# Layer norm: the variance by a full 128x128 matrix product, root and reciprocal on whole chunks

**Profile.** One profiled execution on the slowest core, in us unless ns is written; L12 is line 12 of the kernel. 1 busy time (PEld: TensorE's weight loads), 2 busy tenths in 40 slices (PEclk: granted clock), 3 DMA queues, 4 the chain that ended last, 5 costly groups with the idle time before them and its releaser, 6 DMA issues. The chain is left out here.

```text
span 2908.4 us, 51191 instructions
## 1 busy us (share of the span) xinstructions
PE 2242.6 (77%) x18608; PEld 1455.5 (50%) x18608; DVE 1866.2 (64%) x3027; ACT 1337.1 (46%) x3123; POOL 1220.8 (42%) x1109
## 2 busy tenths in 40 slices
PE   5776888879688878658787787888487778767886
PEld 4665455553456553512222222288365557655764
DVE  4997777743677743477777777334267645428993
ACT  1111688852688863215555555665012357411211
POOL 2663566620466630113333331403424610629990
PEclk8998999989899989858988968889688999868997
DMA  1001200000000000202121121132300222200000
GB/s 38 1 1 37 68 2 2 2 9 1 33 2 2 2 9 0 73 11 70 35 61 42 34 60 24 59 88 75 93 1 14 77 69 68 72 20 1 1 1 30
DMA packets 88083, 93.54 MB, mean 32 GB/s; under 512 B 14204, under 2 KB 69663, under 8 KB 86815
## 3 DMA queue, kind: packets, MB, share of 16 engines
q1 hardware_dynamic: 59038, 63.30, 7.3%
q0 software_dynamic: 8192, 16.79, 2.0%
q10 hardware_dynamic: 20608, 10.23, 1.2%
HBM read 51.48 MB, written 38.40 MB: 31 GB/s over the span
## 5 line engine op out<-in xcount | busy, mean ns | idle before, releaser
L535 ACT ACTIVATE a_pr<-a_st 128x512 f32<-128x512 f32 (+1 forms) x512 | 267.1, 576 | 240.2 <-PE a_st L423 238.5
L662 DVE TENSOR_REDUCE a_tops<-a_ab 128x8 f32<-128x1024 f32 (+1 forms) x240 | 262.4, 1147 | 132.7 <-PE a_ab L322 129.3
L873 PE MATMUL a_ct_ps<-a_ident,a_pv 128*128 128x128 f32 x2048 | 256.8, 286 | 83.9 <-DVE a_pv L999 83.9
L873 PEld LDWEIGHTS a_ct_ps<-a_ident,a_pv 128*128 128x128 f32 x2048 | 245.1, 200 | 113.6 <-DVE a_pv L999 112.3
L2325 ACT ACTIVATE f0w_ex<-f0w_sv_ps,f0w_shift,f0w_rnorm 128x128 f32<-128x128 f32 x512 | 228.8, 467 | 70.4 <-DVE f0w_shift L2475 70.4
L322 PE MATMUL a_ab<-a_kx,a_qx 48*128 48x128 bf16 (+3 forms) x1152 | 161.1, 312 | 103.3 <-DVE a_tops L662 54.4
L423 PE MATMUL a_st<-a_qx,a_kx 51*128 51x512 bf16 (+3 forms) x768 | 204.7, 370 | 2.9 <-ACT a_pr L535 1.5
L2400 POOL TENSOR_TENSOR f0w_rnorm<-f0w_clipped,f0w_minus_half 128x16 f32<-128x16 f32 x64 | 188.2, 2941 | 22.6 <-DVE f0w_clipped L2435 22.3
L606 POOL TENSOR_SCALAR_AFFINE_SELECT a_pr<-a_pr 128x512 f32<-128x512 f32 x128 | 81.6, 637 | 276.1 <-ACT a_pr L535 182.0
L2407 POOL TENSOR_TENSOR f0w_ex<-f0w_ex,f0w_inv 128x512 f32<-128x512 f32 x128 | 133.2, 1041 | 115.1 <-DVE f0w_inv L2484 115.1
L1412 PE MATMUL f_h_ps<-f_xT,f_wc 128*128 128x128 f32 x1248 | 172.0, 283 | 4.1 <-DVE f_xT L1507 4.1
(11 more groups left out here) (362 smaller groups left out, 5533.5 us busy)
## 6 DMA issues: line engine op xcount, KB each, us to landing
a_stacked<-a_part SPq DMA_DIRECT2D x48, 256.0 KB
f_xin<-slots_x SPq DMA_DIRECT2D x36, 256.0 KB, 2.9
slots_y<-f_y ACTq DMA_DIRECT2D x36, 256.0 KB, 2.4
a_kx<-a_stacked SPq DMA_DIRECT2D x32, 192.0 KB, 3.6
a_qx<-a_stacked SPq DMA_DIRECT2D x32, 192.0 KB, 4.5
slots_x<-f0w_zeros SPq DMA_DIRECT2D x1, 3520.0 KB, 14.3
f1r_hall<-in_f_wall SPq DMA_DIRECT2D x1, 3088.0 KB, 10.0
f2r_hall<-in_f_wall SPq DMA_DIRECT2D x1, 3088.0 KB, 11.9
```

Source lines behind the costliest of these rows:

```text
L535: nc.scalar.activation(pr[:, i % PRS, e, at:CH], st[:, n % STB, 0:CH - at], ACT.Exp, scale=SCALE8).then_inc(exp_done, 1)
L662: nc.vector.tensor_reduce(out, ab[:, sl, :, 0:cols].rearrange("p j (a n) -> p j a n", n=P), AX.X, ALU.max).then_inc(ab_read["dve"], 1)
L873: mm = nc.tensor.matmul(ct_ps[:, 0:P], pv[:, i % 2, g].rearrange("p h d -> p (h d)"), ident[:], start=g == 0, stop=g == HEADS - 1)
```

**Timings so far.**

- median of 3 runs: 2912.21 us (2911.2 to 2918.76)
- profiled execution, time and span: 2910.12 us, 2908.4 us
- PE (TensorE matmul) busy: 2242.6 us, 77%
- DVE (VectorE) busy: 1866.2 us, 64%
- ACT (ScalarE) busy: 1337.1 us, 46%
- POOL (GpSimd) busy: 1220.8 us, 42%
- mean granted TensorE clock: 0.889

**Task.**

```python
def _layernorm(x, axis=-1, eps=1e-05):
    m = jnp.mean(x, axis=axis, keepdims=True)
    v = jnp.var(x, axis=axis, keepdims=True)
    return (x - m) / jnp.sqrt(v + eps)

# in _layer of _L0_ffn_ref, which is called twice (DEPTH = 2)
h = shift_token(x)
mu = h.mean(-1, keepdims=True)
var = h.var(-1, keepdims=True)
h = (h - mu) / jnp.sqrt(var + 1e-05) * lg + lb
...
xn = _layernorm(x, axis=-1)
x = x + _L0_attn_ref(xn, ...) + _L0_ffn_ref(xn, ...)
xn = _layernorm(x, axis=-1)
x = x + _L1_attn_ref(xn, ...) + _L1_ffn_ref(xn, ...)
xn = _layernorm(x, axis=-1)
x = x + _L2_attn_ref(xn, ...) + _L2_ffn_ref(xn, ...)
xn = _layernorm(x, axis=-1)
x = x + _L3_attn_ref(xn, ...) + _L3_ffn_ref(xn, ...)
```

**Patch.** The vector of averages becomes a full 128 x 128 matrix, all entries 1/128. It is now the stationary operand and the squares of a chunk the moving one, so one product of 512 columns leaves the variance of each token in all 128 partitions. The root and the reciprocal work on 128 x 512 instead of 128 x 4. The four spreading products and the copy of the centred chunk are gone: the last multiplication reads the centred chunk from PSUM, where it now has five buffers instead of three, and the reciprocals from SBUF.

```diff
@@ -83,16 +83,14 @@
 def layernorm(nc, name, src, dst, tables, gain=None, shift=None):
 
     centre, average, eps_col, ident = tables
-    CB = CH // P
+    CR = 5
     with ExitStack() as ctx:
         s = Scope(nc, ctx, name)
-        sq = s.sb("sq", [P, 2, CH])
-        std, rstd = s.sb("std", [P, NCH, CB]), s.sb("rstd", [P, NCH, CB])
-        cen_ps, var_ps, bc_ps = s.ps("cen_ps", [P, 3, CH]), s.ps("var_ps", [P, 2, CH]), s.ps("bc_ps", [P, 2, CH])
+        sq, std, rstd = s.sb("sq", [P, 2, CH]), s.sb("std", [P, 2, CH]), s.sb("rstd", [P, 2, CH])
+        cen_ps, var_ps = s.ps("cen_ps", [P, CR, CH]), s.ps("var_ps", [P, 2, CH])
         warmed = s.sem("warmed")
-        centred, kept, squared, collected = s.sem("centred"), s.sem("kept"), s.sem("squared"), s.sem("collected")
-        rooted, inverted, spread_out, scaled, shifted = (s.sem("rooted"), s.sem("inverted"), s.sem("spread_out"),
-                                                         s.sem("scaled"), s.sem("shifted"))
+        centred, squared, collected = s.sem("centred"), s.sem("squared"), s.sem("collected")
+        rooted, inverted, scaled, shifted = s.sem("rooted"), s.sem("inverted"), s.sem("scaled"), s.sem("shifted")
 
         def chunk(t, n):
             return t[:, n * CH:n * CH + CH]
@@ -101,86 +99,71 @@
             @block.tensor
             def _(pe):
                 def centring(n):
-                    if n >= 3:
-                        pe.wait_ge(kept, n - 2)
-                        pe.wait_ge(squared, n - 2)
-                    nc.tensor.matmul(cen_ps[:, n % 3], centre[:], chunk(src, n), start=True, stop=True).then_inc(centred, 1)
+                    if n >= CR:
+                        pe.wait_ge(scaled, n - CR + 1)
+                    nc.tensor.matmul(cen_ps[:, n % CR], centre[:], chunk(src, n), start=True, stop=True).then_inc(centred, 1)
 
                 def variance(n):
                     pe.wait_ge(squared, n + 1)
                     if n >= 2:
                         pe.wait_ge(rooted, n - 1)
-                    for j in range(CB):
-                        mm = nc.tensor.matmul(var_ps[:, n % 2, j:j + 1], sq[:, n % 2, j * P:j * P + P], average[:],
-                                              start=True, stop=True)
-                    mm.then_inc(collected, 1)
-
-                def spread(n):
-                    pe.wait_ge(inverted, n + 1)
-                    if n >= 2:
-                        pe.wait_ge(scaled, n - 1)
-                    for j in range(CB):
-                        mm = nc.tensor.matmul(bc_ps[:, n % 2, j * P:j * P + P],
-                                              rstd[:, n, j:j + 1].broadcast_to([P, P]), ident[:], start=True, stop=True)
-                    mm.then_inc(spread_out, 1)
+                    nc.tensor.matmul(var_ps[:, n % 2], average[:], sq[:, n % 2], start=True, stop=True).then_inc(collected, 1)
 
                 centring(0)
                 centring(1)
-                for n in range(NCH + 1):
+                for n in range(NCH):
                     if n + 2 < NCH:
                         centring(n + 2)
-                    if n < NCH:
-                        variance(n)
-                    if n >= 1:
-                        spread(n - 1)
+                    variance(n)
 
             @block.scalar
             def _(act):
-                nc.scalar.activation(std[:, 0, 0:1], eps_col[:], ACT.Sqrt).then_inc(warmed, 1)
-                act.wait_ge(warmed, 1)
-                for n in range(NCH):
+                def square(n):
                     act.wait_ge(centred, n + 1)
                     if n >= 2:
                         act.wait_ge(collected, n - 1)
-                    nc.scalar.activation(sq[:, n % 2], cen_ps[:, n % 3], ACT.Square).then_inc(squared, 1)
+                    nc.scalar.activation(sq[:, n % 2], cen_ps[:, n % CR], ACT.Square).then_inc(squared, 1)
+
+                def root(n):
                     act.wait_ge(collected, n + 1)
-                    nc.scalar.activation(std[:, n], var_ps[:, n % 2, 0:CB], ACT.Sqrt, bias=eps_col[:]).then_inc(rooted, 1)
-                    if gain is not None and n >= 2:
-                        act.wait_ge(scaled, n - 1)
-                        nc.scalar.activation(chunk(dst, n - 2), chunk(dst, n - 2), ACT.Identity, bias=shift
-                                             ).then_inc(shifted, 1)
-                if gain is not None:
-                    for n in range(NCH - 2, NCH):
-                        act.wait_ge(scaled, n + 1)
-                        nc.scalar.activation(chunk(dst, n), chunk(dst, n), ACT.Identity, bias=shift).then_inc(shifted, 1)
+                    if n >= 2:
+                        act.wait_ge(inverted, n - 1)
+                    nc.scalar.activation(std[:, n % 2], var_ps[:, n % 2], ACT.Sqrt, bias=eps_col[:]).then_inc(rooted, 1)
+
+                def move(n):
+                    act.wait_ge(scaled, n + 1)
+                    nc.scalar.activation(chunk(dst, n), chunk(dst, n), ACT.Identity, bias=shift).then_inc(shifted, 1)
+
+                nc.scalar.activation(std[:, 0, 0:1], eps_col[:], ACT.Sqrt).then_inc(warmed, 1)
+                act.wait_ge(warmed, 1)
+                for n in range(NCH + 3):
+                    if n < NCH:
+                        square(n)
+                    if 1 <= n <= NCH:
+                        root(n - 1)
+                    if gain is not None and n >= 3:
+                        move(n - 3)
 
             @block.vector
             def _(dve):
-                def keep(n):
-                    dve.wait_ge(squared, n + 1)
-                    nc.vector.tensor_copy(chunk(dst, n), cen_ps[:, n % 3]).then_inc(kept, 1)
-
                 def invert(n):
                     dve.wait_ge(rooted, n + 1)
-                    nc.vector.reciprocal(rstd[:, n], std[:, n]).then_inc(inverted, 1)
+                    if n >= 2:
+                        dve.wait_ge(scaled, n - 1)
+                    nc.vector.reciprocal(rstd[:, n % 2], std[:, n % 2]).then_inc(inverted, 1)
 
                 def scale(n):
-                    dve.wait_ge(spread_out, n + 1)
-                    dve.wait_ge(kept, n + 1)
+                    dve.wait_ge(inverted, n + 1)
                     if gain is None:
-                        ins = nc.vector.tensor_tensor(chunk(dst, n), chunk(dst, n), bc_ps[:, n % 2], ALU.mult)
+                        ins = nc.vector.tensor_tensor(chunk(dst, n), cen_ps[:, n % CR], rstd[:, n % 2], ALU.mult)
                     else:
-                        ins = nc.vector.scalar_tensor_tensor(out=chunk(dst, n), in0=chunk(dst, n), scalar=gain,
-                                                             in1=bc_ps[:, n % 2], op0=ALU.mult, op1=ALU.mult)
+                        ins = nc.vector.scalar_tensor_tensor(out=chunk(dst, n), in0=cen_ps[:, n % CR], scalar=gain,
+                                                             in1=rstd[:, n % 2], op0=ALU.mult, op1=ALU.mult)
                     ins.then_inc(scaled, 1)
 
-                for n in range(NCH + 1):
-                    if n < NCH:
-                        keep(n)
-                    if n < NCH:
-                        invert(n)
-                    if n >= 1:
-                        scale(n - 1)
+                for n in range(NCH):
+                    invert(n)
+                    scale(n)
 
 
 def narrow_attention(nc, name, w, c, xn, res, norm, routed, hall, wall):
@@ -2646,7 +2629,7 @@
         s = Scope(nc, ctx, "all")
         x = s.sb("x", [P, TOK])
         xn = s.sb("xn", [P, TOK])
-        centre, average = s.sb("centre", [P, P]), s.sb("average", [P, 1])
+        centre, average = s.sb("centre", [P, P]), s.sb("average", [P, P])
         eps_col, ident = s.sb("eps_col", [P, 1]), s.sb("ident", [P, P])
         norm_tables = centre, average, eps_col, ident
 
@@ -2707,7 +2690,7 @@
     f = np.float32
     c = {}
     c["centre"] = np.eye(P, dtype=f) - f(1.0 / P)
-    c["average"] = np.full((P, 1), 1.0 / P, f)
+    c["average"] = np.full((P, P), 1.0 / P, f)
     c["eps_col"] = np.full((P, 1), EPS, f)
     c["ident"] = np.eye(P, dtype=f)
     c["identb"] = np.eye(P).astype(bf)
```

**Forecast.** The prediction took VectorE, at about 4.0 us a chunk, to bound each norm. Four norms losing 14.6 us and two with gain losing 13.7 us sum to 86 us, giving 2998 us, range 2984 to 3010 us.

**Effect.** Run time went up by 2.9%.

| | before | after |
|---|---|---|
| median | 2912.18 us (2908.82 to 2924.56, 6 runs) | 3000.42 us (2990.48 to 3002.86, 6 runs) |
| ratio, 95% interval | | 1.0294 (1.0272 to 1.0316) |
| span of the profiled execution | 2908.4 us | 2995.4 us |
| DVE busy | 1866.2 us | 1983.9 us |
| PE busy | 2242.6 us | 2218.8 us |

A forecast was written before the change was run, and what follows sets the result against it.

The forecast's parts named there:

- The main mechanism: In each norm, VectorE's reciprocal of 512 elements plus the multiplication needs about 4.0 us a chunk and becomes the limit.
- the other side: Wide reciprocal costs only 0.69 us; TensorE limits at 2.1 us a chunk; about 2897 us; chance of faster 0.03.
- The price of the reciprocal: On VectorE in each norm: 6.25 ns an element over 0.15 us, so 3.35 us for 512 elements.
- the ring of the three engines: Norm before the change: no engine full, each chunk waits on TensorE, ScalarE and VectorE in turn, 2.2 us a chunk.
- The period of a chunk: VectorE in a norm after the change: reciprocal 3.35 us plus multiplication 0.69 us, overlapping a little, about 4.0 us.
- No overlap with other work: Each norm stands alone between two barriers, so its length counts in full, six times.
- The start of a norm: First norm: variance product adds 1.8 us from 19.8 us, root 0.6 us, so first reciprocal at about 22.2 us.
- the two with gain: The two norms with gain lose about 13.7 us, since the longer scaling and the shift are partly there already.

The follow-up runs named there:

- the kernel with 256 columns: Changed kernel with the reciprocal over the first 256 of 512 columns, a constant in the others; 2926.57 us, 1.0031 of the kernel before.

**Why the prediction was right.**

The time forecast was 2998 us, in a range of 2984 to 3010 us; 3000.4 us was measured, against 2912.2 us before. The main mechanism was right. The reading of what limited the kernel before and the price of the other side were wrong, and neither entered the forecast time. That it came within 2.4 us is in part luck: the norms lost 2.5 us less than forecast, and 4.9 us were lost outside them, where the forecast had nothing.

**The main cause.** The reciprocal on VectorE pays for every element, and the change widened it from 4 to 512. One took 0.175 us before and 3.34 us after, 48 of them in the kernel, and it made VectorE the limit of every norm. With the reciprocal alone cut back to 4 columns (the other 508 held a constant), and all else of the change kept, the kernel took 2872.0 us against 3000.4; with a wide reciprocal alone added to the kernel before, it took 3020.6 us against 2912.5, the kernel before as measured again beside these experiments.

**The price of the reciprocal.** The forecast drew a line through 175, 253 and 353 ns for 4, 16 and 32 elements and read 3.35 us for 512, sixteen times beyond the last point. The groups of VectorE show 3.343 us for 512, and 1.743 us in the kernel with 256 columns:

```profile
L153 DVE RECIPROCAL ln_rstd<-ln_std 128x256 f32<-128x256 f32 x32 | 55.8, 1743 | 21.9 <-ACT ln_std L131 21.9
```

The slope from 256 to 512 is (3343 - 1743) / 256 = 6.25 ns, the slope that the forecast had read. An ordinary VectorE operation of this kernel has another: a multiplication of two tiles took 0.691 us for 512 elements and 2.291 us for 2,048, or 1.04 ns an element. The row for 2,048, of the changed kernel:

```profile
L982 DVE TENSOR_TENSOR a_pv<-a_sp_ps,a_qkv 128x2048 f32<-128x2048 f32 x64 | 146.6, 2291 | 2.2
```

The reciprocal costs six times as much for each element. The Trainium skill, in "Vector Engine (DVE) Microarchitecture Reference", section 5.2, states 1.0417 ns per column for built-in operations of one or two sources; the 1.04 ns of the multiplication agree. The reciprocal has one source and took 6.25 ns here, so for it the measurement decides. In "VectorE: DVE Perf Modes", section "First, the fixed hardware budget", the Trainium skill calls the reciprocal an iterative divide with a repeat count of 8. No run here shows that count, and it is not to be read as a price: the traces show six times the time of an ordinary element.

**What limited a norm before.** The forecast said that no engine was full in a norm and that a chunk waited on the ring of the three engines. The trace shows TensorE full: it was busy for 144.9 of the 152.9 us of the six norms, and in the steady part of the first norm its products follow each other without idle time:

```profile
23.49 1.02 PE L107 MATMUL ln_cen_ps<-all_x,all_centre 128*128 128x512 f32 x2
24.35 0.95 PE L114 MATMUL ln_var_ps<-all_average,ln_sq 128*128 128x1 f32 x8
25.16 1.14 PE L123 MATMUL ln_bc_ps<-all_ident,ln_rstd 128*128 128x128 f32 x8
26.13 1.02 PE L107 MATMUL ln_cen_ps<-all_x,all_centre 128*128 128x512 f32 x2
```

A chunk took 2.64 us there (23.49 to 26.13): 0.86 for centring, 0.81 for the four small variance products and 0.97 for the four spreading ones. Only the last chunks, with no centring left, came faster, which gives the mean of 2.2 us that the forecast stated. The error did not touch the forecast time, since the norm's length before was read as it stood; but it hid what the change saves.

**The period of a chunk.** Forecast 4.0 us, measured 3.98 us (multiplications at 23.92 and 27.90 us). It is the sum of one reciprocal and one multiplication on VectorE, less a little overlap.

**No overlap with other work.** The forecast counted each norm in full, because it stands between two barriers. The six norms grew by 83.3 us in all and the span by 87.0 us.

**The start of a norm, a term that was mis-sized.** The forecast put the first reciprocal at 22.2 us, 7.6 us after the first norm began; it came at 20.53 us, 6.3 us after it began, and 6.4 to 7.5 us in the other five. Two sizes were off. The third product and the variance product ran faster in this execution (4.67 us for three products instead of 5.28, 1.02 us for the variance product instead of 1.8). The root took 0.69 us, not the 0.59 us of the square, which goes the other way. So the first norm lost 13.3 us where 14.6 were forecast; the other three without gain lost 14.1 to 15.0 us, the two with gain 12.9 and 13.8 where 13.7 were forecast; in sum the norms lost 83.3 us where the forecast had 85.8.

**What lies outside the norms.** The forecast had nothing there; the changed kernel's trace has 4.3 us more between the norms. No run ties that part to the change. The traces with reciprocals of 4 and 256 columns had 2436.0 and 2448.0 us there against 2435.7 before, so it doesn't grow with the width. It is also less than one kernel varies by itself: the 13 executions of the kernel before ran from 2904.6 to 2922.8 us, the five with a mean granted clock of 0.890 or more all below 2909.7 us, the eight with 0.888 or less all above 2911.5 us. A piece of 0.8 us can be seen in a stage that starts on the lower clock: see the last section.

**The other side.** The forecast priced the case of a cheap reciprocal at 2.1 us a chunk on TensorE and 2897 us in all. The chance was rightly small, but the price was wrong. By the forecast's own terms (first reciprocal at 22.2 us, eight chunks of 2.1 us, so an end at 39.0 us instead of 39.6) a norm would be 0.6 us shorter, not the 2 to 3 us stated. And the terms were too dear: with a reciprocal of 0.18 us TensorE needed 1.72 us a chunk, since a product shown as 1.02 us is followed by the next one 0.86 us after its start, and the time was 2872.0 us. Against the 2.64 us of before this is the spreading saved, with one full product (0.86 us) in place of four small ones (0.81 us). All else in the change is therefore worth some 40 us (2912.5 - 2872.0) to this kernel; the reciprocal takes that and 88 us more.

**What to carry to other kernels.**

Before a value is computed where it stands in all partitions, so as to save a spreading step, ask what each operation costs per element and not per instruction: here the variances of a chunk cost TensorE 0.86 us in 512 columns and 0.81 us in 4, while the reciprocal on VectorE costs 3.2 us more. Prices at three small sizes in the trace were enough to read the wide one, as two of them would have been; look for them in the groups by shape. Look too at which engine is full in the stretch before the change, as it tells what the change can win: here TensorE was, and taking the small products off it was worth 40 us as long as the reciprocal stayed narrow. And where a stage stands between barriers, the time of a chunk on its limiting engine, times the chunks, plus the time to the first one, gives its new length closely: 6.3 + 8 x 3.98 = 38.2 us for the first norm, where 38.3 were measured. The time to the first one is the less certain term.

**What the runs showed of the hardware.**

**TensorE's clock.** It was lower where VectorE held the norm back. Its granted clock over the fourth norm was 0.89 before, with TensorE busy for 24.5 of 25.3 us, and 0.72 after, with 20.9 of 39.4 us (1.0 is 2.4 GHz, 0.5 is 1.2 GHz). Once the first reciprocal runs this costs the norm nothing, since VectorE is the limit, but the next stage stays longer on the lower level. The first products of the stage behind the third norm, of the kernel before:

```profile
1101.50 1.92 PE L2541 MATMUL f0g_a_ps<-f_ht,f0g_w 128*128 x2 [3.12 <-DVEq L2559]
1103.22 1.91 PE L2542 MATMUL f0g_g_ps<-f_ht,f0g_w 128*128 x2
1104.92 1.11 PE L2541 MATMUL f0g_a_ps<-f_ht,f0g_w 128*128 x2
```

and of the changed kernel:

```profile
1142.89 2.07 PE L2524 MATMUL f0g_a_ps<-f_ht,f0g_w 128*128 x2 [15.74 <-DVEq L2542]
1144.75 1.91 PE L2525 MATMUL f0g_g_ps<-f_ht,f0g_w 128*128 x2
1146.46 1.69 PE L2524 MATMUL f0g_a_ps<-f_ht,f0g_w 128*128 x2
```

Each row is a pair of passes. TensorE had idled 3.12 us before and 15.74 us after. The first two pairs took 1.91 to 2.07 us in both kernels, and the third took 1.69 us instead of 1.11. The 10 us from the norm's end on had a granted clock of 0.83 before and 0.68 after, and the whole stage up to the next norm took 82.29 us instead of 81.52: under a microsecond behind this norm. The Trainium skill, in "TensorE: Matmul & The Clock Gate", Part 1, describes these two levels of the clock, the lower one after idling; the rows agree.

**A slope that holds from 4 to 512.** The reciprocal stays on its line over more than a hundredfold of widths: 6.25 ns an element, and 0.14 to 0.15 us beside them at 4, 16, 32, 256 and 512 elements (175, 253, 353, 1743 and 3343 ns). The forecast had to assume this beyond 32.
